# Graph attention layer: one 192-column product per edge tile, and one-hots from a broadcast load

### What is the reference?

```python
h_trans = features @ Watt_w.T + Watt_b
h_src, h_dst = h_trans[src], h_trans[dst]
e_raw = jnp.sum(h_dst * jnp.tanh(h_src + e_r), axis=-1, keepdims=True)
e_ij = leaky_relu(e_raw * scaling)
exp_e = jnp.exp(e_ij - segment_max(e_ij, dst)[dst])
alpha = exp_e / (segment_sum(exp_e, dst)[dst] + 1e-09)
h_neigh = segment_sum(features[src] * alpha, dst)
h_out = leaky_relu((features + h_neigh) @ W1_w.T + W1_b + ((features * h_neigh) @ W2_w.T + W2_b))
x = layernorm(x + h_out)
```

### Which lines change?

The transposed one-hot is no longer made by TensorE and ScalarE: the window's dst values are loaded to all 128 partitions, and VectorE compares them with the node of each partition. The three parts of h form one moving operand of 192 columns, so a tile takes one product; the dot product multiplies tanh, broadcast three times, and sums 192 elements. The rows now wait in four PSUM banks by chunk, two tiles in each. SyncE's loop is written out, with one base load per step. The gathers of the first two windows take rows of x (during the head) instead of table rows, and TensorE projects them. Some work of the last windows changes places.

```diff
             def expand(b, c):
+                pe.wait_ge(hotT_built[c // 2], b.n + 1)
...
-                for g in range(*piece(p)):
-                    for part in range(3):
-                        last = pe.matmul(expanded(g), hotT[b.two][:, g, :], h3[b.two][:, part, :],
-                                         start=(part == 0), stop=(part == 2))
-                last.then_inc(hd_ready[p], 1)
+                if c >= 2:
+                    pe.wait_ge(scored[c - 2], b.n + 1)
+                elif follows(b, 1):
+
+                    pe.wait_ge(scored[c + 2], b.n)
+                for g in CHUNKS[c]:
+                    last = pe.matmul(expanded(g).rearrange("p a d -> p (a d)"), hotT[b.two][:, g, :],
+                                     h3[b.two][:, :, :].rearrange("p a d -> p (a d)"), start=True, stop=True)
+                last.then_inc(hd_ready[c], 1)
...
-                if exists(nxt):
-                    transpose_hot(nxt, 0)
-                    transpose_hot(nxt, 1)
+                if exists(b):
+                    expand(b, 2)
                 if exists(prev):
                     sum_edges(prev, 0)
+                if exists(b):
+                    expand(b, 3)
...
+            def build_hotT(b, p):
...
+                dve.tensor_scalar(hotT[b.two][:, a:z, :],
+                                  dst_all[b.two][:, :].rearrange("p (e g) -> p g e", g=TILES)[:, a:z, :],
+                                  node[:, 0:1], None, ALU.is_equal).then_inc(hotT_built[p], 1)
...
-                        out=edge[b.two][:, g, :], in0=edge[b.two][:, g, :],
+                        out=expanded(g), in0=edge[b.two][:, g:g + 1, :].to_broadcast([P, 3, D]),
                         in1=expanded(g), scale=1.0, scalar=0.0,
...
+            def load_dst_all(b):
+                sp.dma_start(dst_all[b.two][:, :], dst[bass.ds(edge_at(b), W)].rearrange("(a w) -> a w", a=1)
+                             .to_broadcast([P, W])).then_inc(dst_all_in[b.two], 16)
...
-                stores_at = base_at(third) if exists(third) else None
-                nodes_at = base_at(b) if exists(b) else None
-                h_at = base_at(ahead) if exists(ahead) and follows(ahead, 2) else None
+                if exists(ahead) and follows(ahead, 2):
+                    bases_at[ahead.n] = base_at(ahead)
...
-                pipeline(sp, step)
+                for n in range(-1, WINDOWS + 3):
+                    step(*(at_block(0, n + j) for j in (-3, -2, -1, 0, 1, 2)))
...
+            for b in (at_block(0, n) for n in range(2)):
+                pool.wait_ge(index_in[b.four], 32)
+                for c, tiles in enumerate(CHUNKS):
+                    for g in tiles:
+                        pool.indirect_dma_start(got[b.four][:, g, D:2 * D], None, x,
+                                                bass.IndirectOffsetOnAxis(ap=src_i[b.four][:, g:g + 1], axis=0))\
+                            .then_inc(gathered[b.four][c], 16)
```

More of the change, by code:

```diff
@@ L69, in gnn_layer @@
     STEPS = [range(a, min(a + STEP, BLOCKS)) for a in range(0, BLOCKS, STEP)]
+    EARLY_STEPS = [(w, c) for w in range(2) for c in range(NC)]
+    HEAD_STEPS = len(STEPS) + len(EARLY_STEPS)
     CHECK_STEP, FALLS_STEP, BRANCH_STEP = 5, 9, 10
@@ L162, in gnn_layer @@
         raw = [sb(f"raw{k}", [P, TILES]) for k in range(2)]
+        dst_all = [sb(f"dst_all{k}", [P, W], I32) for k in range(2)]
+        node = sb("node", [P, 1])
+        node_all = sb("node_all", [P, WINDOWS])
         base = sb("base", [P, 1])
@@ L227, in gnn_layer @@
                        .rearrange("p (b d) -> p b d", d=STATE) for t in got]
-        ps_hd = [bank(f"ps_hd{k}") for k in range(NP)]
-        ps_hot = [bank(f"ps_hot{k}", BF16) for k in range(NP)]
+        ps_hd = [bank(f"ps_hd{k}") for k in range(CHUNK)]
         ps_row = bank("ps_row")
@@ L291, in gnn_layer @@
         hot_built = by_chunk("hot_built")
-        hot_ps = by_piece("hot_ps")
-        hot_sb = by_piece("hot_sb")
-        hd_ready = by_piece("hd_ready")
+        hotT_built = by_piece("hotT_built")
+        dst_all_in = [sem(f"dst_all_in{k}") for k in range(2)]
+        sel_set = sem("sel_set")
+        node_set = sem("node_set")
+        g_new_done = sem("g_new_done")
+        hd_ready = by_chunk("hd_ready")
         added = by_chunk("added")
@@ L314, in gnn_layer @@
         own = {name: sem(f"dve_{name}") for name in
-               ("rel", "base", "score", "fwd", "bwd", "row", "gap", "first", "last",
+               ("rel", "base", "node", "score", "fwd", "bwd", "row", "gap", "first", "last",
                 "sum", "den", "rden", "z1", "z2", "y", "bn", "aggr", "rstd", "own")}
@@ L326, in gnn_layer @@
         g_args, g_exps = arg_done, weights_done[0]
-        g_sent_done, g_sums_ps, g_new_done = row_done, back_ps, hot_ps[0]
+        g_sent_done, g_sums_ps = row_done, back_ps
         g_own = own["rel"]
@@ L338, in gnn_layer, with head_shape @@
         block = ctx.enter_context(nc.Block())
+        def head_shape(s):
+            if s < len(STEPS):
+                return P, len(STEPS[s]) * D
+            return D, len(CHUNKS[EARLY_STEPS[s - len(STEPS)][1]]) * P
         def pipeline(e, step):
@@ L361, in edge_at, with final @@
             return E - W if b.known and b.n == FINAL else b.n * W
+        def final(b):
+            return b.known and b.n == FINAL
         def follows(b, n):
@@ L373, in expanded @@
         def expanded(g):
-            k = g % (2 * CHUNK)
-            return ps_hd[g // (2 * CHUNK)][:, k * D:(k + 1) * D]
+            k = g % 2 * 3 * D
+            return ps_hd[g // 2 % CHUNK][:, k:k + 3 * D].rearrange("p (a d) -> p a d", d=D)
         def node_rows(t, b, a, z):
@@ L503, in step @@
                     if follows(b, BUFS):
-                        sp.wait_ge(consts, 5)
                         sp.wait_ge(y_done, b.n - (BUFS - 1))
-                    load_nodes(b, nodes_at)
+                    load_nodes(b, bases_at[b.n])
                 if exists(ahead) and follows(ahead, 2):
-                    sp.wait_ge(consts, 5)
                     sp.wait_ge(h_left_set, ahead.n - 1)
                     load_indices(ahead)
-                    load_h(ahead, h_at)
+                    load_h(ahead, bases_at[ahead.n])
+                    sp.wait_ge(hotT_built[NP - 1], ahead.n - 1)
+                    load_dst_all(ahead)
                 if exists(third):
-                    store_nodes(third, stores_at)
+                    store_nodes(third, bases_at.pop(third.n))
             def general_tile(t):
@@ L549, in _ @@
                 sp.wait_ge(table_out, 16 * (len(STEPS) + 1))
+                bases_at = {n: base_at(at_block(0, n)) for n in range(2)}
                 for n in range(2):
-                    load_h(at_block(0, n), base_at(at_block(0, n)))
-                pipeline(sp, step)
+                    load_dst_all(at_block(0, n))
+                    load_h(at_block(0, n), bases_at[n])
+                for n in range(-1, WINDOWS + 3):
+                    step(*(at_block(0, n + j) for j in (-3, -2, -1, 0, 1, 2)))
                 sp.wait_ge(stored, 16 * (WINDOWS + 1))
@@ L564, in _ @@
                                base=0, pattern=[[-1, P]], channel_multiplier=1).then_inc(consts, 1)
+            for b in (at_block(0, n) for n in range(2)):
[5 more added lines that the diff above has]
+                            .then_inc(gathered[b.four][c], 16)
             pool.wait_ge(consts, 5)
             def gather(third, before, prev, b, nxt, ahead):
-                if not exists(b):
+                if not exists(b) or not follows(b, 2):
                     return
@@ L644, in copy_xT @@
             def copy_xT(s):
-                n = len(STEPS[s]) * D
+                p, n = head_shape(s)
                 act.wait_ge(xT_ps, s + 1)
@@ L657, in place_x @@
                 act.activation(hx[:, a:z, D:2 * D], x_piece[k][:, :, :], ACT.Copy).then_inc(x_set, 1)
-            for s in range(len(STEPS)):
+            for s in range(HEAD_STEPS):
                 copy_xT(s)
@@ L664, in _, with copy_sel @@
             act.activation(w12T[:, :], ps_misc[:, 0:D], ACT.Copy).then_inc(w_sb, 1)
[L666 to L679, removed]
+            def copy_sel(b):
+                act.wait_ge(hotT_built[NP - 1], b.n + 1)
+                if follows(b, BUFS):
+                    act.wait_ge(carry_ps, b.n - (BUFS - 1))
+                act.activation(sel[b.four][:, :], hotT[b.two][:, TILES - 1, P - 1:P], ACT.Copy).then_inc(sel_set, 1)
             def split_h(b, part):
@@ L749, in step @@
                 if exists(b):
+                    copy_sel(b)
                     tanh(b, 0)
@@ L753, in step @@
                     split_h(nxt, 0)
-                    copy_hot(nxt, 0)
                 if exists(prev):
@@ L760, in step @@
                     split_h(nxt, 1)
-                    copy_hot(nxt, 1)
                 if exists(prev):
                     weigh(prev, 1)
+                if final(b):
+                    set_ids(b)
```

(100 more changed lines are left out.)

11 lines of the change are left out of this document (4 added, 7 removed).

### What does the profiler show before the change?

How to read it: one execution, slowest core, us unless ns; L and a number is a source line. 1 busy time by engine, 2 the same in 40 slices (tenths; PEclk the granted TensorE clock), 3 DMA queues, 4 the chain that set the end, 5 groups by cost and what they waited for, 6 DMA issues and landing times.

```text
span 3088.9 us, 45039 instructions
## 1 busy us (share of the span) xinstructions
PE 1597.1 (52%) x11357; PEld 1352.2 (44%) x11357; DVE 1261.0 (41%) x7377; ACT 1405.2 (45%) x3896; POOL 1583.6 (51%) x1674
## 2 busy tenths in 40 slices
PE   4355555555545555555555555555554555555555
PEld 3244444444444444444444444444444444444444
DVE  2244433444443444443344444334444334444444
ACT  2254444444444444444444444444444444444445
POOL 3545555555555555555555555555555555555551
PEclk7555555555555555555555555555555555555555
DMA  5222222222222222222222222222222222222220
GB/s 177 55 59 60 59 59 55 61 58 58 59 59 60 55 59 58 59 59 60 54 60 60 58 59 59 61 55 60 59 58 59 59 58 58 59 59 59 59 61 23
DMA packets 169471, 187.56 MB, mean 61 GB/s; under 512 B 126210, under 2 KB 126422, under 8 KB 169443
## 3 DMA queue, kind: packets, MB, share of 16 engines
q0 software_dynamic: 53280, 109.22, 13.9%
q1 hardware_dynamic: 115185, 77.11, 9.2%
q10 hardware_dynamic: 978, 0.91, 0.1%
HBM read 177.02 MB, written 10.07 MB: 61 GB/s over the span
## 4 chain that ended last, share of the span: by engine, by line
PE 37%; issue 36%; DVE 16%; ACT 7%; another core or an unknown queue 4%; DMA 1%; DVEq 0%; ACTq 0%; SPq 0%
PE ps_acc L905 23%; PE ps_hd L862 7%; ACT weight L726 5%; DVE hot L1106 4%; DVE ps_row L1149 3%; DVE edge L1128 2%; PE ps_row L874 2%; PE ps_acc L920 2%; DVE edge L1117 1%; PE ps_acc L904 1%; PE ps_spare L911 1%; DVE dst_rel L1080 1%; DVE edge_max L1159 1%; PE ps_misc L915 1%
## 5 line engine op out<-in xcount | busy, mean ns | idle before, releaser
L582 POOL DMA_INDIRECT got<-table,src_i x1665 | 1582.5, 950 | 1443.5 <-issue 1345.0
L905 PE MATMUL ps_acc<-got,weight 128*128 128x65 f32 x3330 | 793.9, 422 | 282.9 <-ACT weight L726 159.7
L905 PEld LDWEIGHTS ps_acc<-got,weight 128*128 128x128 f32 x3330 | 735.1, 329 | 356.9 <-DVE sums L1178 232.6
L862 PE MATMUL ps_hd<-h,hotT 128*128 128x64 bf16 x4995 | 391.0, 239 | 895.6 <-issue 864.8
L862 PEld LDWEIGHTS ps_hd<-h,hotT 128*128 128x128 bf16 x4995 | 338.6, 132 | 960.9 <-issue 912.9
L696 ACT ACTIVATE edge<-edge 128x256 f32<-128x256 f32 (+1 forms) x444 | 176.9, 398 | 1197.9 <-DVE edge L1117 1050.2
L726 ACT ACTIVATE weight<-hot,arg 128x128 f32<-128x128 bf16 x1665 | 506.4, 384 | 4.6 <-DVE arg L1165 4.6
L1149 DVE TENSOR_TENSOR_SCAN ps_row<-row_gap,row_max,ps_row 1x256 f32<-1x256 f32 x109 | 80.9, 743 | 728.1 <-PE ps_row L874 728.1
L1128 DVE CUSTOM_DVE_ANT_0 edge<-edge,ps_hd 128x64 f32<-128x64 f32 x1665 | 268.5, 215 | 148.7 <-ACT edge L696 86.7
L1212 DVE RECIPROCAL rstd<-std 128x1 f32<-128x1 f32 x111 | 18.2, 164 | 722.5 <-issue 587.0
L847 PE MATMUL ps_hot<-ident,hot 128*128 128x128 bf16 x1665 | 218.9, 309 | 158.4 <-DVE hot L1106 135.3
(11 more groups left out here) (117 smaller groups left out, 1356.5 us busy)
## 6 DMA issues: line engine op xcount, KB each, us to landing
edge<-in_edge_attr SPq DMA_DIRECT2D x111, 480.0 KB
got<-table,src_i POOLq DMA_INDIRECT x1665
table<-hx SPq DMA_DIRECT2D x12, 512.0 KB
hw<-table SPq DMA_DIRECT2D x111, 32.0 KB
xw<-in_x SPq DMA_DIRECT2D x111, 32.0 KB, 2.1
out<-y_out SPq DMA_DIRECT2D x111, 32.0 KB
x_piece<-in_x SPq DMA_DIRECT2D x3, 768.0 KB, 6.6
row_i<-in_dst SPq DMA_DIRECT2D x110, 1.0 KB
```

The lines of the kernel that those rows point to most:

```text
L582: pool.indirect_dma_start(got[b.four][:, g, 0:2 * D], None, table, bass.IndirectOffsetOnAxis(ap=src_i[b.four][:, g:g + 1], axis=0))\
L862: last = pe.matmul(expanded(g), hotT[b.two][:, g, :], h3[b.two][:, part, :], start=(part == 0), stop=(part == 2))
L905: last = pe.matmul(a_sum, weight[:, g, :], got[b.four][:, g, D:2 * D + 1], start=(g == 0), stop=(g == TILES - 1))
```

### How fast was the old version?

| what | value |
|---|---|
| time, median of 3 | 3098.61 us (3098.61 to 3102.35) |
| profiled execution, its own time / span | 3090.66 us / 3088.9 us |
| busy: PE, PEld, DVE, ACT, POOL | 1597.1, 1352.2, 1261.0, 1405.2, 1583.6 us |
| mean DMA rate; q0 (gathers), q1 (loads and stores) | 61 GB/s; 13.9%, 9.2% of 16 engines |
| granted TensorE clock, mean | 0.506 |

### What was expected?

It took a coupled cycle of TensorE's stops, VectorE's scan, SyncE's loads and GpSimd's gathers to bound the loop. 3099 - 913 - 40 + 280 = 2426, plus 60 for remaining crawl: 2490 us, range 2250 to 2900.

### What happened to the run time?

The kernel now needs 3.1% more time.

The changed kernel takes 3195.73 us (median of 10 runs, 3164.16 to 3235.86) where the kernel before took 3095.31 us (10 runs, 3086.20 to 3105.71) beside it. The ratio is 1.0307, with a 95% interval of 1.0265 to 1.0349.

What follows compares the result with a forecast made beforehand.

Steps and rivals of the forecast that it cites:

- only 4 products then stand ahead of the transposes that the scan waits for, so I expect most of the 913 us to go: TensorE's stop amid 45 products for h: 30 products leave each window, so its 913 us of waits were subtracted.
- If the crawl belongs to the gathers and not to the number of products: Alternative case: TensorE merely crawls in the next sums instead, and the time stays near 2,900 us.
- SyncE has fewer instructions between its loads, so indices come earlier: SyncE's loads: fewer instructions between them bring the indices earlier, counted as a gain without a size of its own.
- gathers of 18.75 us a window: GpSimd's 15 gathers at 0.95 + 0.30 us each make 18.75 us a window, 2,081 us in all.
- VectorE's cost: VectorE's added work a window: 2.0 us for dots over 192 elements and about 1.5 us for the one-hot, 3.5 us.
- the 280 us that I put on the path: Of VectorE's added 3.5 us a window, 2.5 us were counted as lengthening the path, 280 us in all.
- The head's 40 us: At the kernel's start, the head overlaps the gathers of two windows, saving perhaps 40 us.
- gathers rule the windows: Floor by GpSimd: about 2,190 us, its 2,081 us and some 110 us for head and tail.
- the load of dst is hidden: Loading dst to all partitions adds 0.98 MB a window, taken to be hidden, at no cost in time.
- My strongest way to a slower kernel: Dense gathers and the added load keep TensorE and SyncE crawling 1.5 us more a window: about 3,500 us; slower had 0.07.

### Why was the prediction wrong?

It said 2490 us, 2250 to 2900, and faster at 0.91. The kernel took 3195.7 us against 3095.3 us, 3.1% more.

The main cause of the loss is SyncE's written-out loop, which starts the gathers at another moment of the step: with the old loop put back and all the rest of the change kept, the kernel takes 3135 us, 1.1% more than before instead of 3.1%. The rest is gathers that became slower.

**The step that failed: "only 4 products then stand ahead of the transposes that the scan waits for, so I expect most of the 913 us to go".** The sum took all 913 us, in which TensorE stops among its products, off the time, as a price per product. They were the place where TensorE happened to be held (idle with its operands there) while GpSimd gathered. In the old kernel with all its 45 products but 4 gathers a window instead of 15, the stop is 13 us, and the time 2165 us instead of 3132. In the old kernel, and in the long gaps of the changed one, a window lasts as long as its gathers (18.5 us), plus 2 to 3 us until the held engine is released, plus what remains to be done from there to the next window's index load. The change removes no gather. TensorE's stop at the products did shrink, to 293 us, and what is left of it is no hold (it is 293 us with 4 gathers too); the scan's wait went from 729 to 111 us. But ScalarE's wait ahead of one copy, over half of it with the operand there, grew from 270 to 834 us, and TensorE's stops for no visible reason within the weighted sums grew from 121 to 359 us. The prediction named this in one sentence ("If the crawl belongs to the gathers and not to the number of products"), put it at 2,900 us, and gave it too little weight.

**The step with the wrong sign: "SyncE has fewer instructions between its loads, so indices come earlier".** They do come earlier, and this cost time. In the old kernel with only SyncE written out, the gathers start 2.8 us after the first scan of the row maxima instead of 5.1 us, and the kernel takes 3469 us instead of 3132. The same with one wait ahead of the index loads starts them at 4.9 us and takes 3080 us, against 3095 us for the old kernel on that chip. Earlier gathers begin to hold before ScalarE has copied the transpose of the node sums. In a long gap, released there, 4.9 us of work remain up to the next edge load, where 0.2 us remained behind TensorE's products. In the whole change 45 of 103 windows have such a gap, of 12.1 us, and 37 a short one, of 5.5 us; the mean went from 8.54 to 9.13 us, which makes 63 of the 114 us between the two traces. With SyncE's loop put back the gap is 8.52 us.

**A term that was taken as constant: gathers of 18.75 us a window.** They went from 18.52 to 18.98 us a window, 49 of the 114 us between the two traces. The cause is VectorE's one-hot of eight tiles: gathers that overlap it take 1.34 us, those that overlap the one of seven tiles 0.95 us. With the eight cut in three and five, gathers took 18.54 us a window instead of 19.01 (both with SyncE's old loop). The load of dst is not the cause: without it the gathers took 18.96 us.

The Trainium skill ("VectorE: DVE Perf Modes", section "What auto-detection actually checks") says that VectorE takes its two-port form for a one-source operation in SBUF if the outermost dimensions of source and destination are both even or equal. The trace agrees for 1.07 ns an element at eight tiles, and for 1.92 at seven: it gives the source's pattern as 7 rows of 128 and the destination's as one run of 896. The Trainium skill ("SBUF — State Buffer", section "Who interferes with whom") says that VectorE in such a form and GpSimd exclude each other from a shared pair of ports; the 1.34 against 0.95 us agree.

**VectorE's cost was mis-sized, and put on the wrong path.** I forecast 3.5 us a window; its busy time grew by 580 us, or 5.2. The dot rose from 215 to 385 ns (forecast 345), the read of its sum from 81 to 139 ns (not forecast), and the one-hots take 2.8 us (forecast 1.5). The 401 ns by which the one-hot was priced is a mean over pieces of 512 and of 384 elements, so four of them are 1.6 us, and it belongs to 16-bit sources; the new one-hot reads int32. But of the 280 us that I put on the path none shows as such with 15 gathers: with the old SyncE loop the gap is 8.52 us, with all of this work in it, and 8.54 us without. With 4 gathers a window the changed kernel takes 398 us more than the old one, so there the work does show.

**The head's 40 us did not come.** The first two windows' gathers start at 5.7 us instead of 42.0, but the third window's at 92.9 instead of 79.7, and the fourth's at 112.8, where it was 113.3.

**Right:** gathers rule the windows, and the load of dst is hidden as far as shown (left out, together with SyncE's wait for it, it won no time). My strongest way to a slower kernel named the added load and longer crawling, 3,500 us; no part of the loss was found in the load, and the longer hold came from where the gathers start.

**Open:** why an engine with its operands ready is held during the gathers, and what picks the engine. The distance from the gathers' start does not decide alone: a transpose 8.1 us behind it was followed by a held copy in one kernel, one 8.2 us behind it by a free copy in another. So the theory did not foresee that a microsecond more on VectorE, with faster gathers, would cost 523 us (3135 to 3658 us, on two chips where the old kernel agreed within 2 us): the copy was held in nearly every window again, and the gap went from 8.52 to 13.75 us. The loading of instructions is not what holds: between 286 and 2958 us of the old kernel's trace no packet moves on an instruction queue, and TensorE stops among its products in every window there.

### What carries over to other kernels?

An engine that idles at "issue" with its operands ready is not explained by its own instructions: look at what another engine does from the start to the end of that idle time, and take that away (here 11 of 15 gathers) before you plan to shorten the instructions. Where a stretch of foreign work holds whoever comes next, place its start by what is left to do after the release. Here an earlier load cost 10% and one wait won it back, so the SyncE part of a change is worth a run of its own.

### What was not expected of the hardware?

- While 15 gathers of 1.25 us run back to back, an engine can show an instruction every 2 us or so, or none, with its operands ready; in the old kernel and in the long gaps it goes on freely 2 to 3 us after the last. With 4 gathers a window TensorE's waits of this kind went from 913 to 13 us.
- SyncE written out, with one base load per step, moved the start of the gathers by 2.3 us in the step, and by that the time by 10.7%.
- A one-hot of 1,024 elements (1.10 us) is shorter than one of 896 (1.72 us), and costs GpSimd 0.4 us per gather that it overlaps.
- The read of an accumulator of VectorE took 139 ns behind a dot of 192 elements that writes to PSUM and 81 ns behind one of 64 that writes to SBUF; which of the two differences counts is not shown.
